# One half of every other expert weight split on Pool instead of ACT, and b2 requested three steps earlier

### Which function is being tuned?

```python
# x: (128 graphs, 128 nodes, 256), adj: (128, 128)
x = x + gnn(layernorm(x), adj, adj, b)      # per node: max over columns of a product with adj
x = x + moe(layernorm(x), Wr, br, W1, b1, W2, b2)

def moe(x):                                  # E = 8 experts, top 2, capacity 1.25
    probs = softmax(xf @ Wr + br); topk_p, topk_i = top_k(probs, 2)
    ...                                      # a position within its expert for each token, tokens over capacity dropped
    h = gelu(einsum('ecd,edf->ecf', expert_in, W1) + b1)       # 256 -> 1024
    expert_out = einsum('ecf,efd->ecd', h, W2) + b2            # 1024 -> 256
    y = zeros.at[tok].add(contrib * w_norm)
```

### What does the change do?

Pool makes the high part of the second half of weights 1, 3, 5, ... 15, at the end of the step in which ACT makes the first half. The consumers' waits follow: `w_hi` counts ACT's parts alone, and `w_hi_pool` Pool's. The load of b2, asked for in step 16 before, is asked for in step 13.

```diff
+        def by_pool(j):
+            return j % 2 == 1
+        def highs_by_act(j, half):
+            return sum(not (k % 2 and by_pool(k // 2)) for k in range(2 * j + half + 1))
...
-                if st.t == HEAD:
+                if st.t == HEAD - 3:
                     sp.dma_start(b2_bc[:], ...).then_inc(b2_in, 16)
...
                         records_out(st, goff, st.slot(goff, 8) // GROUP)
                         records_out(st, goff - 1, st.slot(goff, 8) // GROUP)
+                if st.at(-1, 2 * E) and by_pool(st.t + 1):
+                    w_high_pool(st.t + 1)
+
+            def w_high_pool(j):
+                wait_alone(pool, w_in[j], 16)
+                if j >= 2:
+                    wait_alone(pool, w_in[j - 2], 16)
+                    wait_alone(pool, w_lo, j - 1)
+                pool.tensor_scalar(w_half(2 * j + 1, 0), w_raw_half(2 * j + 1), WS, None, ALU.mult).then_inc(w_hi_pool, 1)
...
-                    act.activation(w_half(2 * j + half, 0), w_raw_half(2 * j + half), ACT.Copy, scale=WS).then_inc(w_hi, 1)
+                    if half == 0 or not by_pool(j):
+                        act.activation(w_half(2 * j + half, 0), w_raw_half(2 * j + half), ACT.Copy, scale=WS).then_inc(w_hi, 1)
...
-                dve.wait_ge(w_hi, 2 * j + 1)
+                dve.wait_ge(w_hi, highs_by_act(j, 0))
...
             def w_lows(j):
-                pe.wait_ge(w_hi, 2 * j + 2)
+                pe.wait_ge(w_hi, highs_by_act(j, 1))
+                if by_pool(j):
+                    pe.wait_ge(w_hi_pool, (j + 1) // 2)
```

More of the change, by code:

```diff
@@ L210, in build @@
         w_hi = sem("w_hi")
+        w_hi_pool = sem("w_hi_pool")
         w_lo = sem("w_lo")
```

### What does the profiler show before the change?

The page is one execution under the profiler, slowest core; times in us unless marked ns, Lnnn a source line. Parts: engine busy times, 40 slices in busy tenths (PEclk is TensorE's granted clock), DMA queues, the critical chain, the costliest instruction groups (busy, mean ns, idle before and its releaser), DMA issues.

```text
span 1593.6 us, 50021 instructions
## 1 busy us (share of the span) xinstructions
PE 1533.3 (96%) x14511; PEld 1331.9 (84%) x14511; DVE 1002.7 (63%) x3594; ACT 995.4 (62%) x2205; POOL 844.4 (53%) x796
## 2 busy tenths in 40 slices
PE   5679999999999999999999999999999999999995
PEld 2348888888888888888888888888888888888884
DVE  5875667667666666766766666676666666543332
ACT  7865666666666666666666666666666666455552
POOL 2635656655555565665555556566555555532222
PEclk9999999999999999999999999999999999999998
DMA  8875655566565665655555577665666645533222
GB/s 290 285 144 101 119 110 119 103 118 102 107 112 100 115 119 109 119 107 109 109 107 110 99 116 118 110 119 102 116 106 107 108 93 102 103 56 42 43 39 24
DMA packets 335463, 175.96 MB, mean 110 GB/s; under 512 B 248496, under 2 KB 324848, under 8 KB 335088
## 3 DMA queue, kind: packets, MB, share of 16 engines
q1 hardware_dynamic: 274560, 86.75, 28.9%
q0 software_dynamic: 50160, 69.24, 24.6%
q10 hardware_dynamic: 10496, 16.78, 3.1%
HBM read 35.93 MB, written 87.60 MB: 78 GB/s over the span
## 4 chain that ended last, share of the span: by engine, by line
PE 91%; DMA 3%; DVE 2%; issue 2%; ACT 1%; POOL 0%; SPq 0%; POOLq 0%; DVEq 0%; ACTq 0%
PE ps_all L983 44%; PE psy L1117 43%; PE psa L983 2%; DMA out<-res,tok 1%; DMA records<-rec,dest 1%; PE psl L983 1%; DMA xta<-rec 1%; DMA w_bytes<-in_L_ffn_W 0%; POOL records L453 0%; ACT w_bytes L513 0%; PE pss L1043 0%; PE pss L1038 0%; PE ps_all L1032 0%; DMA xin<-in_x 0%; DVE stats L636 0%
## 5 line engine op out<-in xcount | busy, mean ns | idle before, releaser
L983 PE MATMUL ps_all<-xt,w_bytes 128*128 128x256 f16 (+1 forms) x6816 | 735.5, 265 | 3.6 <-DMA xt<-records 3.3
L476 POOL DMA_INDIRECT out<-res,tok x263 | 424.6, 1614 | 584.0 <-DVE res L928 472.8
L1117 PE MATMUL psy<-w_bytes,hidden 128*128 x6312 | 712.4, 273 | 1.3 <-DVE res L917 1.1
L983 PEld LDWEIGHTS ps_all<-xt,w_bytes 128*128 x6816 | 638.4, 98 | 81.5 <-issue 6.2
L1117 PEld LDWEIGHTS psy<-w_bytes,hidden 128*128 128x128 f16 x6312 | 609.9, 98 | 76.3 <-issue 1.7
L942 DVE SCALAR_TENSOR_TENSOR hidden<-h,hidden 128x512 f16<-128x512 f32 x528 | 341.7, 689 | 445.9 <-ACT hidden L601 444.9
L587 ACT ACTIVATE h<-ps_all,b_col 128x256 f32<-128x256 f32 (+1 forms) x1136 | 432.4, 459 | 239.0 <-PE ps_all L983 177.9
L453 POOL DMA_INDIRECT records<-rec,dest x256 | 270.0, 1055 | 99.8 <-issue 77.6
L601 ACT ACTIVATE hidden<-h 128x512 f16<-128x512 f32 x528 | 306.4, 642 | 0.0
L555 ACT ACTIVATE shift<-amax,gb_col 128x1 f32<-128x1 f32 x128 | 37.7, 294 | 175.6 <-DVE amax L967 174.1
L445 POOL TENSOR_SCALAR var_eps<-mv 128x1 f32<-128x1 f32 x128 | 119.8, 936 | 47.9 <-DVE mv L641 47.6
(11 more groups left out here) (138 smaller groups left out, 751.3 us busy)
## 6 DMA issues: line engine op xcount, KB each, us to landing
xin<-in_x SPq DMA_DIRECT2D x64, 256.0 KB, 3.4
out<-xin SPq DMA_DIRECT2D x128, 128.0 KB, 2.2
w_bytes<-in_L_ffn_W ACTq DMA_DIRECT2D x14, 1024.0 KB, 7.5
out<-res,tok POOLq DMA_INDIRECT x263
records<-rec,dest POOLq DMA_INDIRECT x256
xt<-records SPq DMA_TRANSPOSE x142, 4.1
hidden<-in_L_ffn_W ACTq DMA_DIRECT2D x2, 1024.0 KB, 7.4
meta<-records SPq DMA_DIRECT2D x121, 9.0 KB, 3.1
```

The costliest lines, as they stand in the source:

```text
L476: pool.indirect_dma_start(out=out, out_offset=bass.IndirectOffsetOnAxis(ap=tok[:, st.slot(off, 8), h:h + 1], axis=0), in_=res[:, slot, h, ...
L983: ins = pe.matmul(psum, a, b, start=n == 0, stop=n == len(parts) - 1)
L1117: ins = pe.matmul(psy[:, h, :], hidden[:, slot, k, c * SLOTS + h * P:c * SLOTS + (h + 1) * P], mats[h % len(mats)][kw], start=c == 0 and n ...
```

### How fast was the old version?

| | before |
|---|---|
| median of 3 runs | 1591.44 us (1591.33 to 1592.56) |
| the profiled execution | 1595.31 us |
| its span | 1593.6 us |
| busy: PE / DVE / ACT / POOL | 96% / 63% / 62% / 53% |
| DMA, mean | 110 GB/s |

### Did it help?

The edit cost 1.5% of the run time.

The change makes the kernel slower: 1619.87 us (median of 4 runs, 1615.70 to 1620.79) against 1592.00 us (median of 4 runs of the kernel before), a ratio of 1.015 with a 95% interval of 1.0133 to 1.0167. The prediction was 1599.5 us with a range to 1606; the direction held, the size did not.

What follows compares the result with a forecast made beforehand. The first 114 us bound the change: TensorE runs almost without a gap behind them, so shifting the first expert product shifts the end. Two longer periods, less 1 us and old waits, sum to about 8 us: 1599.5 us, range 1592.5 to 1606.

Steps and rivals of the forecast that it cites:

- the place in Pool's queue: Pool's steps: weights 7, 11 and 15 come behind the same step's record scatters, so step 8 starts some 7 us late.
- the scatters of step 5: Pool, first scatters: with step 6's they run from 43.66 to 56.05 us by the rows, less the 1 us credited to ACT.
- ACT's saved time: First steps: ACT gives up eight activations, half of a 1.99 us pair, but ends waits only there; credited with 1 us.
- the distance between the groups of scatters: Four-step period: grows from 21.05 us to about 25.7 for weight 7, then somewhat less, about 3.5 us, for weight 11.
- 2 us for Pool's operation: Pool's half weight: estimated at 2 us with no row at this size; 1 us would give about 1596 us, 3.5 about 1605.
- 2 us for TensorE's difference products behind it: TensorE behind Pool's weight 7: the difference takes 2 us, so step 8 starts near 60 us.
- catch-up of VectorE: VectorE during the delay of step 8: it uses that time to catch up, which returns about 2.7 us per period.
- The first down product: TensorE's first product with W2: begins near 122.5 us instead of 114.83, with the b2 gain included.
- the stretch between the start of the last group of scatters and the first up product: End of the head: weight 15 waits for the last scatter, Pool ends at 106 us, the first expert product begins near 110.
- the forecast's 12.5 us: TensorE, first to second expert product: the second follows without its old waits, from near 110 to near 122.5 us.
- The other four weights: Pool's weights 1, 5, 9 and 13: they fall where Pool has time; no loss was counted for them.
- The term of the earlier b2 load: TensorE at step 17: the earlier load removes its 2.70 us wait for the transposed record.

### Why the direction was right and the size wrong

**The main cause, as forecast, is the place in Pool's queue.** The prediction said that weights 7, 11 and 15 stand behind the record scatters of their step in Pool's program, and that TensorE, whose difference products for the low part of those weights (the raw weight less its f16 high part) wait for them in program order, stands still with everything behind it. That is what made the kernel 1.5% slower: TensorE waited 11.78, 8.60 and 8.68 us, each time until Pool's operation ended, and its first down product, the expert product with W2 behind the first up products with W1, began 26.2 us later. With Pool making only weights 3, 7, 11 and 15 the kernel took 1.012 of before; with only weights 1, 5, 9 and 13, which have no scatter of the same step ahead of them, it took 0.9992; and with weights 3, 7, 11 and 15 put ahead of the step's scatters, 1.0022. So Pool is not too slow as such for this work; it is the 5 us of four scatters, and what they delay in turn, that cost.

**The step that failed first in time: the scatters of step 5 were taken to start where they did, less 1 us.** The forecast credited ACT's saved time with 1 us in the first steps. No such gain is seen (the indices of the first scatter were ready at 43.33 us, 42.67 before), and the first scatter began 6.0 us after them instead of 1.0, at 49.38 and not 42.7. That is 6.7 us of the miss. With Pool's added waits alone put into the kernel before, and none of its added operations, the gap was 5.5 us and the kernel took 1.0029 of before: the added instructions bring it, not the operations. That Pool then waits for its code fits the traces and is not shown. A note of the Trainium skill, "Runtime: NRT & Kernel Launch", section "Instruction fetch mechanics", has the next block of code fetched while the present one runs, with the cost of a crossing mostly hidden. If the gap is such a fetch, it was not hidden here.

**The step that failed most: the distance between the groups of scatters, a period of four steps, was put at 25.7 us; it was 30.95, and 29.76 the next time.** Its terms were 2 us for Pool's operation, 2 us for TensorE's difference products behind it, and a catch-up of VectorE of 2.7 us. Neither the first nor the last of these came from a row, and no run shows either at that size. Pool's operation took 2.80 us. The products took 4.6 us, because TensorE came out of the wait at a granted clock of 0.50, the lower of its two levels of 1.2 and 2.4 GHz. The forecast priced work behind a long wait by rows from ahead of it. With TensorE kept busy through the waits by products whose result is overwritten, the clock stayed at 1.00, the products took 2.3 us, and the distances were 27.83 and 27.52 us. A sentence of the Trainium skill, "TensorE: Matmul & The Clock Gate", section "What's actually happening", bears on this: the engine's default state is throttled, and activity releases it. The two traces agree, with 0.50 behind the idle wait and 1.00 behind the busy one. The catch-up did not come: from ACT's start on weight 7's low part to the next group of scatters the kernel before took 12.1 us (52.62 to 64.71) and the changed kernel 12.2 (68.17 to 80.33). With TensorE kept busy it was 10.6 (62.49 to 73.09), a return of 1.5 us.

**The sum.** The first down product was forecast near 122.5 us and began at 140.94, 18.4 us later: 6.7 from the first scatter, 9.2 from the two periods (60.7 us against 43.3 before and the forecast growth of 8.2), and 2.6 from the stretch between the start of the last group of scatters and the first up product (18.41 us against 15.8), where again the products ran at the low clock (3.8 us instead of 2). From the first up to the first down product the forecast's 12.5 us held (12.44). Of the 18.4 us, the clock is 6.8 by the run that kept TensorE busy. The time missed by 20.4 us: besides these 18.4, the rows came from an execution of 1595.31 us, 3.9 above the median to which the forecast was added, and 1.6 us went from what lies behind the first down product; the rest is rounding.

**The other four weights had nearly the time that the forecast gave them.** It said that weights 1, 5, 9 and 13 fall where Pool has time. With these alone on Pool, TensorE waited 0.94 us for weight 5 and for weight 9, not at all for weights 1 and 13, and the kernel took 0.9992 of before.

**The term of the earlier b2 load was right in the wait, and small.** TensorE's wait of 2.70 us for a transposed record went, as forecast, and with the earlier load alone the kernel took 0.9973 of before. But the first down product then began no earlier (114.70 us against 114.76): TensorE waited 3.96 us for ACT ahead of the second up product, and that took 8.07 us instead of 6.83. The 1.6 us that the earlier load takes from what lies behind are there in the whole change too.

**The range was too narrow for its reason.** It was spread by the length of Pool's operation alone, 1 to 3.5 us, and that was 2.80 us, inside it. What it left out is what a new wait does to the engine that waits, and a late first scatter.

### What carries over to other kernels?

Work given to a less busy engine is as late as what stands ahead of it in that engine's program order: look up when the consumer wants it, and count the queue up to there, rather than the engine's busy share (53% here, and TensorE still waited 8.6 to 11.8 us). Where a change makes TensorE wait for several microseconds, price the work behind the wait at the low clock, if a trace shows it there (here 4.6 us instead of 2.3), and carry each stretched piece through every period of the loop. Parts of a change that look like one are best timed apart: here the early b2 load gave 0.3%, four of the weights took about 0.2% of that back (0.9992 against 0.9973), and the other four cost 1.5% (1.012 against 0.9973).

### What did the runs show of the hardware that was not expected?

Pool's scaling of 128x1024 from f32 to f16 took 2.80 to 3.06 us, where ACT's takes 1.04 us and VectorE's two-input operation of that size 1.20 us. The Trainium skill, "GPSIMD Engine Reference", section "Engine selection", calls Pool's one-input operations roughly line-rate. Set against VectorE's 1.20 us this trace does not agree, by a factor of 2.3.

VectorE's operations that ran beside it were sometimes stretched. Two rows of VectorE's timeline of the changed kernel, at the start of Pool's operations at 60.62 and 91.94 us:

```profile
60.75 1.07 DVE L667 TENSOR_SCALAR xs<-xin,mv,rstd 128x256 f32<-128x256 f32 x1
...
92.21 1.86 DVE L650 SCALAR_TENSOR_TENSOR w_bytes<-w_bytes 128x1024 f16<-128x1024 f32 x1
```

The first has a median of 0.40 us over its 128 instances, and the second takes 1.20 us elsewhere. What the two engines share there was not tried.

The gap of 3.2 to 6.0 us ahead of Pool's first scatter came with 17 more instructions ahead of it on Pool, and not with 10 or 7. Where it came without any added operation, the kernel took 1.0029 of before, so instructions that only wait can cost time here.
